# Three convolution rows of the first image pair with two taps stacked, and row transfers on two semaphores

### Which function is being tuned?

```python
x = x + conv3x3(sign(_gn(x)), sign(weight)) * scale          # 64 -> 64 channels, padding 1
n = _gn(x)
r = relu(batchnorm(w_reduce @ n + b_reduce))                 # 64 -> 16 channels
ker = w_span @ r + b_span                                    # 49 taps x 16 groups, for each pixel
x = x + sum over (ki, kj) of shifted(n, ki, kj) * ker[ki, kj]   # 7 x 7, the kernel differs per pixel
```

### What does the change do?

Rows 4 to 6 of the first pair take the form that the second pair has: four copies, issued by the sync engine when the first pair's signs are done, put the signs of these rows and the same rows shifted by one into two areas of the patches' tile, and each row is three full matmuls and six of half the columns. Apart from that, the transfers that read the sums back count on two semaphores in turn, and transfer e waits for transfer e - 2 instead of e - 1.

```diff
+FIRST_PAIRED = 4
...
-        rows_in = sem("rows_in")
+        rows_in = [sem(f"rows_in{i}") for i in range(2)]
...
+        def rows_landed(e):
+            return rows_in[e % 2], 16 * (e // 2 + 1)
...
+        paired_first = [X[:, b, 0:(H - CR * FIRST_PAIRED) * (W + 2)].bitcast(BF16).rearrange("p (h w) -> p h w", w=W + 2)
+                        for b in range(2)]
...
             sp.wait_ge(zeroed, ZEROS)
+            sp.wait_ge(sgn_ready, SIGNS)
+            for b in range(2):
+                for shift in range(2):
+                    first = C * (b ^ shift)
+                    sp.dma_start(paired_first[b][first:first + C],
+                                 sgn[C * b:C * (b + 1), 0, CR * FIRST_PAIRED + shift:H + shift, :]).then_inc(paired_first_in, 16)
             sp.wait_ge(sgn_ready, SIGNS * PAIRS)
...
-            sp.wait_ge(rows_in, 16 * BY_ROWS)
+            sp.wait_ge(*rows_landed(BY_ROWS - 2))
+            sp.wait_ge(*rows_landed(BY_ROWS - 1))
...
-                if e > 0:
-                    act.wait_ge(rows_in, 16 * e)
+                if e > 1:
+                    act.wait_ge(*rows_landed(e - 2))
...
-                act.wait_ge(rows_in, 16 * (GROUP_FIRST[group] + GROUP_STEPS[group]))
+                last = GROUP_FIRST[group] + GROUP_STEPS[group] - 1
+                act.wait_ge(*rows_landed(last - 1))
+                act.wait_ge(*rows_landed(last))
...
+            def first_paired_row(row):
+                if row % 2 == 0:
+                    turn("conv", 0, row // 2)
+                pe.wait_ge(sgn_ready, SIGNS)
+                pe.wait_ge(paired_first_in, PAIRED_LOADS)
+                pe.wait_ge(convpair_ready, 4)
+                to, at = conv_bank(0, row), CR * (row - FIRST_PAIRED)
+                for dw in range(KC):
+                    pe.matmul(to[:, 0:CW], convw[:, 2 * KC + dw, :],
+                              sgn[:, 0, CR * row + 2:CR * row + 2 + CR, dw:dw + W], start=(dw == 0), stop=False)
+                for dw in range(KC):
+                    for b in range(2):
+                        mm = pe.matmul(to[C * b:C * (b + 1), 0:CW], convpair[:, b, dw, :],
+                                       paired_first[b][:, at:at + CR, dw:dw + W], start=False, stop=(dw == KC - 1))
+                mm.then_inc(conv_ready, 1)
...
-            for row in range(CHUNKS):
+            for row in range(FIRST_PAIRED):
                 conv_row(0, row)
+            for row in range(FIRST_PAIRED, CHUNKS):
+                first_paired_row(row)
```

More of the change, by code:

```diff
@@ L238, in build @@
         paired_in = sem("paired_in")
+        paired_first_in = sem("paired_first_in")
         conv_ready = sem("conv_ready")
@@ L713, in rows @@
                     act.wait_ge(arranged, 2 * group)
-                if e > 0:
-                    act.wait_ge(rows_in, 16 * e)
+                if e > 1:
+                    act.wait_ge(*rows_landed(e - 2))
                 src = bass.AP(tensor=G.tensor, offset=e * 128 * N, ap=[[JY * 8, 16], [8 * N, 16], [1, JY * 8]])
-                act.dma_start(U[at:at + 16].rearrange("m g y n -> m g (y n)"), src).then_inc(rows_in, 16)
+                act.dma_start(U[at:at + 16].rearrange("m g y n -> m g (y n)"), src).then_inc(rows_in[e % 2], 16)
             def arrange(group):
-                act.wait_ge(rows_in, 16 * (GROUP_FIRST[group] + GROUP_STEPS[group]))
+                last = GROUP_FIRST[group] + GROUP_STEPS[group] - 1
+                act.wait_ge(*rows_landed(last - 1))
+                act.wait_ge(*rows_landed(last))
                 if group > 0:
```

### What does the profiler show before the change?

How to read it: one execution, slowest core, us unless ns; L and a number is a source line. 1 busy time by engine, 2 the same in 40 slices (tenths; PEclk the granted TensorE clock), 3 DMA queues, 4 the chain that set the end, 5 groups by cost and what they waited for, 6 DMA issues and landing times.

```text
span 224.6 us, 5356 instructions; the slowest of 8 cores (221.0 to 224.6 us)
## 1 busy us (share of the span) xinstructions
PE 211.9 (94%) x2236; PEld 108.2 (48%) x2236; DVE 180.3 (80%) x232; ACT 59.9 (27%) x71; POOL 140.4 (63%) x161
## 2 busy tenths in 40 slices
PE   7979999999789999999799999999999999988994
PEld 3435557753434445566244544445444445444542
DVE  2489988945499899965469899899899899997964
ACT  2244577164002931224410101000102051114111
POOL 6037043000299977772569999999999976694740
PEclk9999999999999999999999999999999999999999
DMA  4993264949996499999999999989999823390403
GB/s 85 272 304 94 49 164 97 239 109 308 319 279 279 152 305 302 279 227 352 193 256 269 303 310 311 298 267 264 273 261 237 268 46 82 104 268 0 166 0 124
DMA packets 13624, 47.82 MB, mean 213 GB/s; under 512 B 1662, under 2 KB 6703, under 8 KB 13423
## 3 DMA queue, kind: packets, MB, share of 16 engines
q1 hardware_dynamic: 8336, 40.34, 62.5%
q10 hardware_dynamic: 5264, 7.15, 11.8%
HBM read 34.26 MB, written 12.03 MB: 206 GB/s over the span
## 4 chain that ended last, share of the span: by engine, by line
POOL 46%; PE 17%; issue 11%; DMA 11%; DVE 8%; ACT 2%; SPq 2%; ACTq 1%; POOLq 0%; DVEq 0%
POOL folded L604 46%; DVE prod L1238 6%; PE ybank L798 5%; DMA patches<-parts_dram 4%; DMA eye<-consts_dram 4%; DMA parts_dram<-parts 3%; PE ybank L897 2%; PE obank L928 2%; ACT parts L668 2%; PE obank L798 2%; PE ybank L977 1%; PE ybank L952 1%; SPq L423 1%; PE obank L936 1%; DVE xs L1252 1%
## 5 line engine op out<-in xcount | busy, mean ns | idle before, releaser
L604 POOL TENSOR_TENSOR folded<-prod 128x448 f32<-128x448 f32 x111 | 126.3, 1147 | 54.1 <-DVE prod L1238 50.5
L1238 DVE TENSOR_TENSOR prod<-ybank,relu 128x896 f32<-128x896 f32 x112 | 121.9, 1096 | 20.0 <-PE ybank L897 10.3
L897 PE MATMUL ybank<-patches,wspan 120*64 120x448 f16 x896 | 93.1, 355 | 3.8 <-DMA patches<-parts_dram 1.5
L897 PEld LDWEIGHTS ybank<-patches,wspan 120*64 120x64 f16 x896 | 46.4, 109 | 52.2 <-DVE prod L1238 20.4
L699 ACT ACTIVATE osb<-obank,alpha 128x448 f32<-128x448 f32 x13 | 8.3, 635 | 82.3 <-DMA signs<-sums_dram 60.1
L928 PE MATMUL obank<-folded,esum 128*32 128x448 f32 x222 | 24.1, 545 | 0.0
L912 PE MATMUL obank<-patches,wbias 120*32 120x448 f16 x448 | 23.8, 354 | 0.0
L912 PEld LDWEIGHTS obank<-patches,wbias 120*32 120x32 f16 x448 | 10.7, 96 | 11.5 <-issue 4.6
L684 ACT ACTIVATE relu<-ybank,red_bias,red_scale 64x392 f32<-64x392 f32 x16 | 11.9, 745 | 15.2 <-PE ybank L878 14.8
L878 PE MATMUL ybank<-xn,wred 64*32 64x196 f32 x256 | 14.4, 580 | 0.0
L936 PE MATMUL obank<-wbias 128*128 128x448 f16 x52 | 12.5, 403 | 1.3 <-POOL wbias L529 1.3
(11 more groups left out here) (120 smaller groups left out, 140.4 us busy)
## 6 DMA issues: line engine op xcount, KB each, us to landing
patches<-parts_dram SPq DMA_DIRECT2D x28, 960.0 KB, 12.6
parts_dram<-parts SPq DMA_DIRECT2D x3, 1024.0 KB, 12.7
sums_dram<-osb ACTq DMA_DIRECT2D x11, 224.0 KB, 9.9
signs<-sums_dram ACTq DMA_DIRECT2D x11, 224.0 KB, 9.1
out_dram<-xs SPq DMA_DIRECT2D x2, 896.0 KB, 4.1
parts_dram<-parts ACTq DMA_DIRECT2D x3, 512.0 KB, 7.3
blocks<-signs SPq DMA_DIRECT2D x4, 290.0 KB, 4.7
parts_dram<-parts SPq DMA_DIRECT2D x4, 256.0 KB, 4.6
```

What stands on the lines that cost most here:

```text
L604: pool.tensor_tensor(folded[:, u % FOLDED, :], prod[:, u % 2, 0, :], prod[:, u % 2, 1, :], ALU.add).then_inc(fold_done, 1)
L897: mm = pe.matmul(bank("unit", p, n)[64 * t:64 * t + 64, h, 0:N], wspan[0:ROWS, stack, 2 * gp + t, h, :], of_group(e, stack, 2 * gp + t), s ...
L1238: dve.tensor_tensor(prod[:, u % 2].rearrange("m h (n c) -> m h n c", c=GC), bank("unit", p, n)[:, :, 0:N].rearrange("m h (n c) -> m h n c" ...
```

### What were the times without the change?

| | |
|---|---|
| median of 3 runs | 225.76 us (225.02 to 227.82) |
| the profiled execution: its own time, its span | 226.42 us, 224.6 us |
| spans of the cores | 221.0 to 224.6 us |
| PE busy | 211.9 us (94%) |
| DVE busy | 180.3 us (80%) |
| POOL busy | 140.4 us (63%) |
| ACT busy | 59.9 us (27%) |
| chain that ended last | POOL 46%, PE 17%, issue 11%, DMA 11%, DVE 8%, ACT 2% |
| granted TensorE clock | 0.999 to 1.000 on all cores |

### What did the forecast say?

The prediction took POOL's folds to set the pace in the long middle, which the change leaves untouched. It added 0.1 us at the start and took 0.2 us off in the tail: 225.76 + 0.1 - 0.2 = 225.7 us, range 224.5 to 227.0.

### Did it help?

New time over old: 1.017, so slower.

The changed kernel takes 229.8 us (median of 4, 228.97 to 231.33), the kernel before 226.35 us beside it (median of 4): ratio 1.017, with a 95% interval of 1.011 to 1.023. It is slower, by 3.5 us between the medians and 3.8 us by the ratio, and outside the range of the prediction; whether by more than 2% the interval leaves open.

What follows compares the result with a forecast made beforehand.

Steps and rivals of the forecast that it cites:

- The saving on PE: First pair's convolution, rows 4 to 6: a row takes about 1.35 us instead of 1.75 us, 1.2 us of PE less over three.
- That VectorE leaves nearly nothing to win: Start: DVE, which adds each row, waited only 0.27 us before the add of row 6, so at most 0.27 us can be won.
- When the copies land: Start: issued from 17.8 to 20.5 us, the last copy lands at 23 to 23.5 us; PE waits over 1 us before row 4.
- The way to slower: Start: last copy lands at 25.2 us, rows end 2.0 us late, total about 227.8 us; slower by over 2% given 0.03.
- The row transfers in the tail: Tail: ScalarE stops waiting for the previous row transfer, nearly all off the path; worth 0 to 0.4 us, say -0.2.

### Why was the prediction wrong?

The change is 1.7% slower because PE waits 3.3 us for the four copies of the signs, on the mean of the cores, and after that wait does the new rows (4 to 6, the last three of the convolution's seven chunks) partly at half clock on 7 of the 8 cores. With the wait alone added to the old rows the kernel takes 230.89 us, against 225.75 us with the same copies issued and not waited for; the 5.1 us between them are the wait and its clock.

The ledger of the convolution, in means of the 8 cores: 12.22 us before; +3.4 us for the wait (3.3 us of idle time, and the 0.16 us by which the last matmul in front of it outlasts the step to the next); -1.15 us for the new form (rows 4 to 6 take 4.18 us at full clock instead of 5.33 us); +1.6 us for the clock (5.78 us instead of 4.18 us); 16.1 us after. The first transposes of the normalized image come 3.8 us later behind the convolution's start, and the time grows by 3.5 us between the medians and 3.8 us by the ratio: hardly anything in between absorbs it.

**The saving on PE: right in size.** Forecast were 1.35 us for a row in the new form, 1.2 us in all. At full clock a row took 1.39 us, and the three saved 1.15 us.

**That VectorE leaves nearly nothing to win: right as far as the time shows it.** The forecast was at most 0.27 us, from VectorE's pause before the add of row 6. With only row 6 in the new form, where nothing is waited for, the convolution is 0.45 us shorter, the transposes come 0.4 us sooner, a little more than forecast, and the time has a ratio of 0.997 (0.994 to 0.999), which the row transfers on two semaphores have by themselves, without any row in the new form.

**When the copies land: the step that failed first.** The forecast took the issue intervals of similar, larger copies, scaled their landing time down by the bytes, and had the last copy in 5.3 to 5.8 us after the signs are done, so that PE would wait 1.05 to 1.55 us. It landed 7.5 us after them on the mean of the cores, and PE waited 3.3 us. The issue was faster than forecast, 2.4 us for four, but a copy of 174 KB took 4.7 us to land at the median, just as one of 290 KB, and the last of the four 5.6 us on the mean of the cores, where the forecast had 2.5 to 3 us. Scaling a landing time by bytes was the error; and the 4.7 us that were scaled were the median of four, the last of the larger copies took 5.3 us. The DMA engines still had loads of the start to finish until about 21 us (seen where the copies had ScalarE's queue and the profile counts the two apart), and the end of the copies ran at 0.28 to 0.42 of their time; what each of these two is worth stays open. Putting the copies on ScalarE's queue left the wait at 3.3 us (ratio 1.014), so it was not the queue that they stood in. The Trainium skill, page "DMA: Bandwidth & Descriptors", section "Issuing engines are not separate DMA queues", says that transfers run on the same 16 engines whichever engine starts them; that run agrees.

**The clock: a step that the forecast did not have.** Its sum let PE wait and then go on at full speed. The trace shows the granted clock at 1.00 while PE works, to 20.67 us, then at 0.59 in 23.0 to 23.5 us and at 0.50 from 23.5 us, all without work on PE. In the rows after it a matmul group took 1.28 and 1.33 us that takes 0.74 and 0.77 us at full clock. With 15 matmuls on zeros put into the wait, rows 4 to 6 took 4.18 us on all cores, and the kernel a ratio of 1.008 instead of 1.017. So in the convolution the clock is 1.6 us of the 3.9 us lost, and the wait, less what the form saves, the other 2.3 us. In the time its share is known only roughly: 228.85 us against 229.8 us, with intervals of the ratios (1.004 to 1.012 and 1.011 to 1.023) that just overlap. The Trainium skill, page "TensorE: Matmul & The Clock Gate", section "HAM oscillation — how this bites in real kernels", describes this: a wait for a DMA lowers the clock, and the work behind it begins slow. The trace agrees, with 0.50 behind a wait of 2.8 to 3.7 us on seven cores; on the eighth, after 3.11 us, the clock stayed at 1.00.

**The way to slower** that the forecast named, a last copy landing 7.5 us after the signs, was what happened, and its price of 2.0 us was the wait alone: on the one core that kept its clock the convolution was 2.1 us longer than before. The clock brought the rest. The forecast gave a change slower by over 2% a chance of 0.03.

**The row transfers in the tail: right that they hardly matter.** ScalarE's waits for them, 60 us before the gathers and 11 us before the arranging, went to zero, and with that half of the change alone the kernel takes 225.69 us, ratio 0.997 (0.993 to 1.001). The waits moved to PE's sums: before the gathers ScalarE waited 22 us for them, and now waits 91.5 us. The 0.2 us that the forecast took off for it cannot be told from nothing.

### What carries over to other kernels?

When work is made to depend on a copy, find when the copy lands before counting what the shorter work saves: from the last issue take the landing time of the last of a row of like transfers, not their median, and do not scale it by bytes. A wait that PE did not have can cost twice, by its length and by the clock behind it, so a faster form may start only with the rows that PE reaches after the data has landed; here one row instead of three gave no wait at all. And look first at who consumes the result: with 0.27 us of pause in the consumer, a shorter PE stage could win a fraction of a microsecond at most.

### What did the runs show of the hardware?

There was no one length of wait behind which the granted clock fell: it fell after a wait of 2.83 us on one core of the changed kernel and held after 3.11 us on another; with the copies on ScalarE's queue it held through 2.96 and 3.42 us on two cores and fell behind 2.60 us on a third. With the row transfers alone one core had it at 0.50 to 0.67 between 14 and 18 us, in the first rows of the convolution; PE had waited 2.28 us for a load up to 12.69 us and then worked at a clock of 1.00 until 14 us. So the length of a wait alone does not say, for a single core, whether the clock falls behind it. What the fall costs was more even: in the changed kernel rows 4 to 6 took 5.7 us on five cores and 6.8 us on two, the slowest core among them, against 4.18 us on the core that kept its clock. Four copies issued in a row did not land alike: those of 174 KB took 3.7, 4.5, 4.7 and 5.6 us in their order (means of the cores of the changed kernel), those of 290 KB on one core of the kernel before 3.2 us for the quickest and 5.3 us for the slowest.
